# The first half of the sort's keys, turned behind three second-layer products instead of ahead of them

**Profile.** The page is one execution under the profiler, slowest core; times in us unless marked ns, Lnnn a source line. Parts: engine busy times, 40 slices in busy tenths (PEclk is TensorE's granted clock), DMA queues, the critical chain, the costliest instruction groups (busy, mean ns, idle before and its releaser), DMA issues. The chain is left out here.

```text
span 5387.9 us, 67250 instructions
## 1 busy us (share of the span) xinstructions
PE 3828.0 (71%) x17777; PEld 2450.6 (45%) x17779; DVE 3145.7 (58%) x10032; ACT 2409.6 (45%) x5559; POOL 2781.9 (52%) x2880
## 2 busy tenths in 40 slices
PE   7587789889888995676777678522666666666663
PEld 7444455556555653344444445421433333333342
DVE  7564556454454655776767767734555555555556
ACT  6232222223222333787877633323444544444444
POOL 0362656565554103666666666446555555555552
PEclk9997999999999997989888888655788788787877
DMA  2322111111111005444444455231111111111111
GB/s 91 75 71 82 40 31 41 28 39 38 29 37 24 10 31 142 115 122 117 119 118 120 125 136 136 78 83 28 30 30 31 29 31 30 30 28 29 30 30 23
DMA packets 291737, 331.29 MB, mean 61 GB/s; under 512 B 80182, under 2 KB 246062, under 8 KB 291366
## 3 DMA queue, kind: packets, MB, share of 16 engines
q0 software_dynamic: 105328, 175.77, 15.2%
q1 hardware_dynamic: 186038, 151.23, 10.1%
HBM read 289.56 MB, written 30.77 MB: 59 GB/s over the span
## 5 line engine op out<-in xcount | busy, mean ns | idle before, releaser
L3108 POOL DMA_INDIRECT st_rows<-tabr,router_rsrc x1072 | 1022.6, 954 | 750.6 <-DVE st_part L3306 447.8
L2438 POOL DMA_INDIRECT all_XT<-tab,graph_gsrc x880 | 843.7, 959 | 482.6 <-issue 236.7
L1455 POOL DMA_INDIRECT st_rows<-tab,graph_gsrc x748 | 735.1, 983 | 570.1 <-PE st_pe L1478 299.1
L2468 PE MATMUL st_po<-all_XT,st_hot 128*128 128x264 f32 x1760 | 569.8, 471 | 152.8 <-issue 85.7
L1704 ACT ACTIVATE st_h<-st_ph,st_shift,st_scale 128x448 f32<-128x448 f32 x448 | 320.7, 724 | 733.7 <-PE st_ph L1566 519.9
L3165 PE MATMUL st_py<-st_w,st_hid 128*128 128x256 f32 x1568 | 527.2, 489 | 55.0 <-issue 50.9
L3127 PE MATMUL st_pad<-st_adr,st_hott 128*128 x1072 | 68.8, 177 | 678.7 <-DVE st_zd L3279 536.6
L2678 DVE TENSOR_TENSOR gat_sum<-gat_sum,st_po 128x264 f32 x880 | 376.2, 428 | 200.4 <-remote 79.6
L2468 PEld LDWEIGHTS st_po<-all_XT,st_hot 128*128 128x128 f32 x1760 | 343.7, 222 | 293.1 <-issue 200.0
L3165 PEld LDWEIGHTS st_py<-st_w,st_hid 128*128 128x128 f32 x1568 | 367.4, 247 | 124.2 <-issue 59.1
L3153 PE MATMUL st_px<-all_XT,st_w 128*128 128x512 f32 (+2 forms) x832 | 406.1, 635 | 18.3 <-ACT st_hid L3213 12.9
(11 more groups left out here) (517 smaller groups left out, 7453.3 us busy)
## 6 DMA issues: line engine op xcount, KB each, us to landing
st_bc<-drowr SPq DMA_DIRECT2D x268, 128.0 KB
st_bc<-drow SPq DMA_DIRECT2D x220, 128.0 KB
st_rows<-tabr,router_rsrc POOLq DMA_INDIRECT x1072
all_XT<-tab,graph_gsrc POOLq DMA_INDIRECT x880
st_xtb<-xtd SPq DMA_DIRECT2D x98, 128.0 KB
st_rows<-tab,graph_gsrc POOLq DMA_INDIRECT x748
tab<-gat_sum SPq DMA_DIRECT2D x7, 924.0 KB
xtd<-all_XT SPq DMA_DIRECT2D x49, 128.0 KB, 1.7
```

The source lines that it names most:

```text
L1455: g.indirect_dma_start(self.rows[:, b, u, :], None, self.R.tab0, bass.IndirectOffsetOnAxis(self.R.gsrc[:, t:t + 1], 0)).then_inc(self.s_ro ...
L2438: g.indirect_dma_start(self.rows[:, b, u, :], None, self.R.tab1, bass.IndirectOffsetOnAxis(self.R.gsrc[:, t:t + 1], 0)).then_inc(self.s_ro ...
L2468: t.matmul(self.po[:, m % self.BANKS, 0:GROW], self.hot[:, q % self.HOTF, u], self.rows[:, q % self.ROWS, u, :], start=True, stop=True).th ...
L3108: g.indirect_dma_start(self.rows[:, b, u, :], None, self.R.tabr, bass.IndirectOffsetOnAxis(self.R.rsrc[:, t:t + 1], 0)).then_inc(self.s_ro ...
```

**Timings so far.**

- timed, median of 3: 4552.12 us
- profiled execution, span: 5387.9 us
- TensorE busy: 3828.0 us (71%)
- VectorE busy: 3145.7 us (58%)
- ScalarE busy: 2409.6 us (45%)
- GpSimd busy: 2781.9 us (52%)

**Reference program.**

```python
# first block's mixture: 8 experts, all applied, weighted by w
w = softmax(mean(x, 0) @ Wr + br)
h = relu(bn(einsum('bfd,edh->bfeh', x, W1) + b1, g1, be1, m1, v1))
h = relu(bn(einsum('bfeh,ehk->bfek', h, W2) + b2, g2, be2, m2, v2))
y = einsum('bfeh,ehd->bfed', h, Wo) + bo
out = einsum('bfed,fe->bfd', y, w)
...
# second block's router: sums by destination over other edges
agg = segment_sum(h[src] * alpha[:, :, None], dst, num_segments=M)
```

**Modification.** TensorE issues the transposes of the keys' first half after the third of the four second-layer products, where it issued them ahead of the first. ScalarE's copy of them moves to the same place in its order. The second half, the bank's order of users, and all work stay.

```diff
@@ TensorE
                 for q in self.share(unit, 0):
                     edges(q)
-                if self.sort.turns(su):
-                    sorting(su, 0)
                 for k in range(4):
                     if e == 7 and more:
                         rest(c + 1, k)
                     layer(c, e, 1, k)
+                    if k == 2 and self.sort.turns(su):
+                        sorting(su, 0)
                 for q in self.share(unit, 1):
                     edges(q)
@@ ScalarE
                 if e == 0:
                     gates_exp(c)
-                if self.sort.turns(su):
-                    keys_turned(su, 0)
                 for k in range(4):
                     hidden(c, e, 1, k)
+                    if k == 2 and self.sort.turns(su):
+                        keys_turned(su, 0)
                 if self.sort.turns(su):
                     keys_turned(su, 1)
```

**Forecast.** TensorE was taken to set the pace in the expert stage's sorting part. 37.6 us of waits plus an estimated 15 us of clock, together about 50 us, times about 0.75 gave 37 us: 4515 us, range 4493 to 4542 us.

**After the run.** Run time went down by 1.3%.

The kernel takes 4487.93 us after the change (median of 4, 4483.73 to 4491.52) against 4551.71 us before (median of 4): a ratio of 0.9865 with a 95% interval of 0.9852 to 0.9878, so 63.8 us less. The prediction said 4515 us, 4493 to 4542 us. In a later comparison the changed kernel took 4490.35 us, ratio 0.9873 (0.9858 to 0.9888).

The account below looks back on a forecast made before the run.

Parts of the forecast that it names:

- The wait before the first half of the keys is what TensorE lacks: Expert stage's sorting part: TensorE idles 32.9 us in ten waits and 5.9 us in two more for VectorE's gated bias.
- Three products cover every wait but the longest, 37.6 us: TensorE, second layer: three products take about 4.6 us, leaving 1.2 us of the 38.8 us of waits; 37.6 us gained.
- A second part comes from the clock behind eight or nine waits, an estimated 15 us: TensorE after a wait: granted clock 0.57 slows products and key turns; 1.5 to 2 us more each, about 15 us.
- The second half comes no later, and ScalarE's copy only slips in ahead of the fourth activation: Sorting units: the keys' second half, needed by VectorE's next step, is not delayed; ScalarE's copy precedes the fourth product's activation.
- Only 0.75 of the sum, 37 us, is counted on, since the profiled execution is longer than the timed ones: Whole sum of about 50 us: VectorE's lag behind TensorE may be smaller without the profiler, so 37 us.
- The way to the other side, that the later keys hold up VectorE's sorting and the next layer: Later keys delay sorting and next bias, later fourth activation the next layer; 14 units lose about 1 us each: 4565 us; slower 0.05.

**Why the direction was right and the size too small.**

The main cause of the outcome: TensorE takes its instructions in order, and in 12 of 14 units it stood before the transposes of the keys until VectorE had added a bias out of the PSUM bank that they share, 39.8 us in sum, with four products ready behind them. Three of these placed ahead leave 1.2 us of the wait. On top of this the granted clock no longer falls to 0.50 behind the waits, which gives back 20.1 us. 38.6 + 20.1 = 58.7 us of the 63.8 us measured, whose 95% interval runs from 55.5 to 67.4 us.

- *The wait before the first half of the keys is what TensorE lacks.* Right. With the bias added earlier by VectorE and TensorE's order left alone, the kernel took 4508.0 us in place of 4551.6, and with both measures 4489.4 us, no less than with the change alone. PSUM — Partial Sum Buffer of the Trainium skill says, in its section on engine and sequencer instructions, that matmuls start and complete in program order. The trace agrees: products that needed nothing from the keys stood 3.48 us behind them.
- *Three products cover every wait but the longest, 37.6 us.* Right, to 1 us: 38.6 us. One product in place of three gave 28 us in total and left 21.6 us of waits, two gave 52 us and left 6.2 us, three left 1.2 us.
- *A second part comes from the clock behind eight or nine waits, an estimated 15 us.* The mechanism was right, the term 5 us too small: in a second profile of the kernel before, spanning 4559.5 us, ten waits are followed by slow matmuls, at 2.0 us each, 20.1 us. In the profile that the prediction was read from there are nine, 17.0 us in sum; a wait of 3.25 us there is followed by matmuls at full speed. With nothing but useless matmuls put into the wait, the kernel became 16 us faster (10 to 23). The section on the clock gate in TensorE: Matmul & The Clock Gate of the Trainium skill gives 1.2 GHz for an idle array and 2.4 GHz for a busy one. The trace agrees here: 0.50 behind a wait of 3.48 us, 1.00 in the same place behind none. It does not agree everywhere: at the start of a chunk of nodes the clock also fell with TensorE busy for 15.23 of the last 15.85 us.
- *The second half comes no later, and ScalarE's copy only slips in ahead of the fourth activation.* Right, and it matters that the copy was moved too. With TensorE's part alone the kernel took 4520.4 us: ScalarE then stands before the keys with three PSUM buffers full, and TensorE waits for it 22.5 us in 14 units. With ScalarE's part alone nothing moved (4551.2 us).
- *Only 0.75 of the sum, 37 us, is counted on, since the profiled execution is longer than the timed ones.* This is the step that failed, and it took 13 us of 50 away (the terms add up to 52.6). The first profile spans 836 us too much, but its sum for this wait was true: 38.8 us there, 39.8 us in the profile that spans 4559.5 us. Nine of the twelve waits agree to 0.3 us between the two. Three differ, by +1.0, -0.8 and -1.7 us, so that the sums agree to 1 us is in part luck. What was stretched in this stage lay elsewhere: TensorE's waits for ScalarE's activations came to 29.2 us in the first profile, in the second none is seen. That an execution is long as a whole says nothing on a single row. Without the discount the forecast would have been 50 us of gain, about 4502 us; with 20.1 us for the clock beside the 37.6 us of waits, 4494 us, a gain of 57.7 us, which is inside the measured interval.
- *The way to the other side, that the later keys hold up VectorE's sorting and the next layer.* Nothing of it shows with three products ahead. With four another wait begins: the second half then waits 0.47 us for ScalarE's copy in each of 14 units, and the kernel takes 4502.0 us.

Beside the two terms, 5.1 us of the 64.4 us by which the expert stage is shorter, from the profile of 4559.5 us to that of the changed kernel, are steps of 1.7 us at the starts of chunks of nodes, where TensorE's clock falls in some executions and not in others. The first profile of the kernel before has none, its second has six, and two of the changed kernel have three each. So no run here ties them to the change, and what makes one execution have them stays open.

**What to carry to other kernels.**

Where an in-order engine waits for one shared buffer, look at what stands ready behind that wait and put just so much of it in front as the wait is long; move the consumer's instructions on the other engine to the same place, or the wait only changes its name. Count the slow matmuls behind a wait as part of its price: here half as much again as the wait. Before a sum from rows is cut because the profiled execution was slow, ask whether these very rows were stretched; compare their durations with those of the same work elsewhere.

**What the hardware showed unexpectedly.**

Two products more for nothing in each of ten units, 3.1 us of matmuls each time, made the kernel 16 us faster. And the length of a wait alone did not tell whether slow matmuls would follow. With the earlier bias, a wait of 2.04 us was followed by four products in 6.18 us, the next one, of 2.05 us, by 7.87:

```profile
1378.58 0.66 PE L1153 MATMUL st_side<-all_ident,st_skey 128*128 128x128 f32 x4 [2.04 <-DVE all_X L1881]
1379.07 6.18 PE L1566 MATMUL st_ph<-st_h,all_XT 128*128 128x448 f32 x16
...
1499.70 0.66 PE L1153 MATMUL st_side<-all_ident,st_skey 128*128 128x128 f32 x4 [2.05 <-DVE all_X L1881]
1500.20 7.87 PE L1566 MATMUL st_ph<-st_h,all_XT 128*128 128x448 f32 x16
```

In the profile that the prediction was read from, a wait of 3.25 us was followed by 6.18 us, one of 2.15 by 7.48.

The clock also fell where TensorE had hardly waited. Ahead of the first layer's products of a new chunk it makes 28 narrow products of 8 columns for the router. In the profile of the kernel before that spans 4559.5 us, where the first two lines are from, TensorE was busy all of those 3.05 us and 15.23 of the 15.85 us before them, at a granted clock of 1.00; over the next 2 us the clock was 0.64, and the eight products took 4.95 us. At another chunk start of that profile it was 0.50, the 1.2 GHz level, over the 2 us behind the narrow products. The last two lines are another chunk start, after the change, where the clock stayed at 1.00 and the same eight took 3.25:

```profile
1083.85 3.19 PE L1527 MATMUL st_side<-ahead_wr,st_xt 128*128 128x8 f32 x28
1086.90 4.95 PE L1566 MATMUL st_ph<-st_xt,all_XT 128*128 128x448 f32 x8
...
1057.29 3.19 PE L1527 MATMUL st_side<-ahead_wr,st_xt 128*128 128x8 f32 x28
1060.34 3.25 PE L1566 MATMUL st_ph<-st_xt,all_XT 128*128 128x448 f32 x8
```

A chunk start costs 0, 1.7 or 3.4 us more in this way, and which of them changes from one execution to the next, also of the same kernel.
